# Gate and up product of the expert blocks with the weights as the fixed operand

### What is the reference?

```python
topk_idx, topk_w = _route(tokens, router_weight, router_bias)      # 4 of 32 experts
gate_vals = jax.nn.silu(jnp.einsum('th,eih->tei', tokens, gate_w)) # h 256, i 128
up_vals = jnp.einsum('th,eih->tei', tokens, up_w)
hidden_vals = gate_vals * up_vals
expert_out = jnp.einsum('tei,ehi->teh', hidden_vals, down_w)
sel = jnp.take_along_axis(expert_out, topk_idx[:, :, None], axis=1)
mixed = (sel * topk_w[:, :, None].astype(sel.dtype)).sum(1)
```

### What does the change do?

The gate and up product swaps its operands: the expert's weights become the fixed operand, the transposed rows stream. The inner rows then come out transposed, and the transpose of them and DVE's copy of it are gone. DVE copies each block's gate and up weights (128x512) into one of four buffers, up to four blocks ahead, and reads the block's weight address itself. The product has four instructions of 128 columns in place of two of 256. Its PSUM tiles rotate over four banks, and the order on TensorE is one block shorter.

```diff
+        WG = 4
+        wgu = [sb(f"wgu{u}", [P, DK * D]) for u in range(WG)]
...
-        def pe_gu(e, b, u, w):
+        def pe_gu(e, b, u):
             n = number(b, u)
             e.wait_ge(SEM["a_xbT"], n + 1)
-            after(e, SEM["v_hb"], n - 1)
-            for k in range(DK):
-                m = e.matmul(bank[2 + u % 2][:, 0:2 * EI], xbT[u % 2][:, k * P:(k + 1) * P],
-                             w_flat[:, bass.ds(w + k * D, D)], start=k == 0, stop=k == DK - 1)
+            e.wait_ge(SEM["v_wgu"], n + 1)
+            after(e, SEM["v_hb"], n - 3)
+            for h in range(2):
+                for k in range(DK):
+                    m = e.matmul(bank[2 + u % 4][:, h * P:(h + 1) * P], wgu[u % WG][:, k * D + h * EI:k * D + (h + 1) * EI],
+                                 xbT[u % 2][:, k * P:(k + 1) * P], start=k == 0, stop=k == DK - 1)
             m.then_inc(SEM["p_gu"], 1)
 
-        def pe_hbT(e, b, u):
+        def pe_down(e, b, u, w):
             n = number(b, u)
             e.wait_ge(SEM["v_hb"], n + 1)
-            transpose(e, bank[4 + u % 2][:, 0:P], hb[u % 2][:, :]).then_inc(SEM["p_hbT"], 1)
-
-        def pe_down(e, b, u, w):
-            n = number(b, u)
-            e.wait_ge(SEM["v_hbT"], n + 1)
             after(e, SEM["a_yb"], n - 1)
-            e.matmul(bank[6 + u % 2][:, 0:D], hbT[u % 2][:, :], w_flat[:, bass.ds(w + 2 * D, D)],
+            e.matmul(bank[6 + u % 2][:, 0:D], hb[u % 2][:, :], w_flat[:, bass.ds(w + 2 * D, D)],
                      start=True, stop=True).then_inc(SEM["p_down"], 1)
...
             for n in range(BLOCKS):
...
-                if left > 4:
-                    pe_xbT(e, b, u + 4)
                 if left > 3:
-                    pe_gu(e, b, u + 3, w[n + 3])
-                if left > 1:
-                    pe_hbT(e, b, u + 1)
+                    pe_xbT(e, b, u + 3)
+                if left > 2:
+                    pe_gu(e, b, u + 2)
                 pe_down(e, b, u, w.pop(n))
...
-        def vec_hbT(e, b, u):
+        def vec_wgu(e, b, u, w):
             n = number(b, u)
-            e.wait_ge(SEM["p_hbT"], n + 1)
-            after(e, SEM["p_down"], n - 1)
-            e.tensor_copy(hbT[u % 2][:, :], bank[4 + u % 2][:, 0:EI]).then_inc(SEM["v_hbT"], 1)
+            after(e, SEM["p_gu"], n - WG + 1)
+            e.tensor_copy(wgu[u % WG][:, :], w_flat[:, bass.ds(w, DK * D)]).then_inc(SEM["v_wgu"], 1)
...
+            e.wait_ge(SEM["ld_we"], 16 * nseq)
+            w = values(mybir.EngineType.DVE, 1, 0)
+            for n in range(WG):
+                vec_wgu(e, 0, n, w.pop(n))
...
             for n in range(BLOCKS):
                 b, u = n // UNROLL, n % UNROLL
                 left = BLOCKS - n
-                if left > 2:
-                    vec_hb(e, b, u + 2)
+                if n % UNROLL == 2 and left > 6:
+                    w.update(values(mybir.EngineType.DVE, 1, n + 6))
                 if left > 1:
-                    vec_hbT(e, b, u + 1)
+                    vec_hb(e, b, u + 1)
+                if left > WG:
+                    vec_wgu(e, b, u + WG, w.pop(n + WG))
                 if left > 2:
                     vec_idx(e, n + 2)
```

More of the change, by code:

```diff
@@ L34 @@
     "g_pow2", "g_row", "g_rs1", "g_rs2", "g_xc", "g_xc2", "ld_base", "ld_cT", "ld_const", "ld_qk", "ld_vo", "ld_w",
[L35 to L40, removed]
+    "ld_we", "ld_x", "ld_xT", "p_av1", "p_av2", "p_den", "p_down", "p_gu", "p_k", "p_out2", "p_pTa", "p_pTb",
+    "p_prT", "p_q", "p_rank", "p_router", "p_s1", "p_s2", "p_setup", "p_sg", "p_shout", "p_spread", "p_su", "p_sum",
+    "p_tab", "p_v", "p_vo", "p_x1T", "p_x2T", "p_xbT", "p_z", "st_base", "st_rowa", "st_rowb", "st_zrow", "v_acc",
+    "v_adr", "v_bk", "v_const", "v_fve", "v_h1", "v_hb", "v_hb1", "v_hs", "v_idx", "v_idx1", "v_key", "v_msel",
+    "v_mx", "v_mxa", "v_mxb", "v_nblk", "v_nmr", "v_o", "v_onehot", "v_own", "v_r", "v_rden", "v_rep", "v_route",
+    "v_setup", "v_sha", "v_shb", "v_sum", "v_tab", "v_ve1", "v_ve2", "v_wgu", "v_zrow",
     *(f"{n}{u}" for n in ("ld_f", "st_out") for u in range(STEPS)),
@@ L224, in build @@
         hb = [sb(f"hb{u}", [P, EI]) for u in range(2)]
-        hbT = [sb(f"hbT{u}", [P, EI]) for u in range(2)]
+        WG = 4
+        wgu = [sb(f"wgu{u}", [P, DK * D]) for u in range(WG)]
         yb = [sb(f"yb{u}", [P, D]) for u in range(YS)]
@@ L638, in pe_out @@
             bases(3)
-            e.wait_ge(SEM["v_hbT"], BLOCKS)
             bases(4)
@@ L763, in _ @@
             pe_xbT(e, 0, 1)
-            pe_gu(e, 0, 0, w[0])
+            pe_gu(e, 0, 0)
             pe_xbT(e, 0, 2)
[L766 to L769, removed]
+            pe_gu(e, 0, 1)
             for n in range(BLOCKS):
@@ L941, in act_gb @@
             after(e, SEM["v_hb"], n - 1)
-            e.activation(gb[u % 2][:, :], bank[2 + u % 2][:, 0:EI], ACT.Tanh, scale=0.5).then_inc(SEM["a_gb"], 1)
+            e.activation(gb[u % 2][:, :], bank[2 + u % 4][:, 0:EI], ACT.Tanh, scale=0.5).then_inc(SEM["a_gb"], 1)
         def act_yb(e, b, u):
@@ L999, in _ @@
             act_gb(e, 0, 1)
-            act_xbT(e, 0, 3)
-            act_gb(e, 0, 2)
             for n in range(BLOCKS):
@@ L1004, in _ @@
                 left = BLOCKS - n
-                if left > 4:
-                    act_xbT(e, b, u + 4)
                 if left > 3:
-                    act_gb(e, b, u + 3)
+                    act_xbT(e, b, u + 3)
+                if left > 2:
+                    act_gb(e, b, u + 2)
                 act_yb(e, b, u)
@@ L1241, in vec_hb @@
             e.wait_ge(SEM["a_gb"], n + 1)
-            e.scalar_tensor_tensor(hb1[u % 2][:, :], gb[u % 2][:, :], 1.0, bank[2 + u % 2][:, 0:EI],
+            e.scalar_tensor_tensor(hb1[u % 2][:, :], gb[u % 2][:, :], 1.0, bank[2 + u % 4][:, 0:EI],
                                    ALU.add, ALU.mult).then_inc(SEM["v_hb1"], 1)
             e.wait_ge(SEM["v_hb1"], n + 1)
-            after(e, SEM["p_hbT"], n - 1)
-            e.tensor_tensor(hb[u % 2][:, :], hb1[u % 2][:, :], bank[2 + u % 2][:, EI:2 * EI], ALU.mult)\
+            after(e, SEM["p_down"], n - 1)
+            e.tensor_tensor(hb[u % 2][:, :], hb1[u % 2][:, :], bank[2 + u % 4][:, EI:2 * EI], ALU.mult)\
                 .then_inc(SEM["v_hb"], 1)
@@ L1339, in _ @@
             vec_hb(e, 0, 0)
-            vec_hb(e, 0, 1)
-            vec_hbT(e, 0, 0)
             for n in range(BLOCKS):
```

### Where does the old version spend its time?

The page is one execution under the profiler, slowest core; times in us unless marked ns, Lnnn a source line. Parts: engine busy times, 40 slices in busy tenths (PEclk is TensorE's granted clock), DMA queues, the critical chain, the costliest instruction groups (busy, mean ns, idle before and its releaser), DMA issues.

```text
span 871.2 us, 23658 instructions
## 1 busy us (share of the span) xinstructions
PE 801.1 (92%) x7881; PEld 658.8 (76%) x7881; DVE 546.1 (63%) x2115; ACT 461.5 (53%) x1150; POOL 408.3 (47%) x501
## 2 busy tenths in 40 slices
PE   7778999999999999999999555899999999999885
PEld 6567788888888888888887444688888888887332
DVE  2244577887788787887788852355555555554366
ACT  1455566655665666655665111466666666665133
POOL 0200235464455546464545662455656555556123
PEclk9999999999999999999999875999999999999999
DMA  6472223243324322342331124855555555552996
GB/s 222 125 174 79 80 69 103 100 136 93 121 76 142 106 103 82 133 124 94 104 127 58 67 86 134 301 163 166 165 162 159 169 165 158 161 170 91 327 401 242
DMA packets 69654, 125.06 MB, mean 144 GB/s; under 512 B 9665, under 2 KB 43329, under 8 KB 69282
## 3 DMA queue, kind: packets, MB, share of 16 engines
q1 hardware_dynamic: 51394, 81.60, 30.3%
q0 software_dynamic: 13776, 37.77, 12.1%
q10 hardware_dynamic: 4368, 4.20, 1.4%
HBM read 73.16 MB, written 50.36 MB: 142 GB/s over the span
## 4 chain that ended last, share of the span: by engine, by line
PE 78%; DMA 6%; POOL 5%; issue 4%; SPq 4%; ACT 2%; DVE 1%; ACTq 0%; POOLq 0%; DVEq 0%
PE banks L584 15%; PE banks L274 11%; PE banks L597 7%; PE banks L393 4%; SPq L623 4%; PE banks L381 3%; PE banks L354 3%; PE banks L314 3%; PE banks L335 3%; PE banks L371 3%; PE banks L326 3%; PE banks L487 3%; PE banks L518 3%; PE banks L541 3%; PE banks L529 3%
## 5 line engine op out<-in xcount | busy, mean ns | idle before, releaser
L1431 POOL DMA_INDIRECT y<-yb_tile,idcol_tile x159 | 153.0, 962 | 123.6 <-ACT yb_tile L948 121.3
L584 PE MATMUL banks<-w_expert_tile,xbT_tile 128*128 x636 | 166.4, 385 | 3.9 <-ACT xbT_tile L786 3.9
L584 PEld LDWEIGHTS banks<-w_expert_tile,xbT_tile 128*128 128x128 f32 x636 | 109.9, 193 | 13.5 <-issue 4.9
L1259 DVE COPY hbT_tile<-banks 128x128 f32<-128x128 f32 x159 | 46.4, 292 | 117.2 <-PE banks L274 117.2
L1398 POOL DMA_INDIRECT routed<-row_tile,idx_tile x64 | 63.3, 989 | 85.0 <-PE banks L410 66.5
L948 ACT ACTIVATE yb_tile<-banks,rowsb_tile 128x256 f32<-128x256 f32 x159 | 75.4, 474 | 48.8 <-PE banks L597 41.5
L597 PE MATMUL banks<-w_expert_tile,hbT_tile 128*128 x318 | 95.7, 383 | 0.0
L1366 POOL TENSOR_TENSOR rs_tile<-ve_tile,half_neg_tile 128x2 f32<-128x2 f32 x16 | 11.5, 717 | 140.6 <-DVE ve_tile L1046 140.6
L1405 POOL DMA_INDIRECT routed<-row_tile,idx_tile x64 | 65.7, 1027 | 17.7 <-issue 17.7
L942 ACT ACTIVATE gb_tile<-banks 128x128 f32<-128x128 f32 x159 | 44.2, 278 | 55.5 <-PE banks L584 55.5
L786 ACT ACTIVATE xbT_tile<-banks 128x256 f32<-128x256 f32 x159 | 59.9, 377 | 25.5 <-PE banks L274 25.2
(11 more groups left out here) (205 smaller groups left out, 1847.0 us busy)
## 6 DMA issues: line engine op xcount, KB each, us to landing
rowsb_tile<-routed SPq DMA_DIRECT2D x159, 129.0 KB, 2.2
w_expert_tile<-y SPq DMA_DIRECT2D x15, 1024.0 KB, 16.6
w_expert_tile<-w_expert SPq DMA_DIRECT2D x16, 768.0 KB, 6.3
cT_tile<-ctxT SPq DMA_DIRECT2D x16, 384.0 KB, 3.4
routed<-zrow_tile SPq DMA_DIRECT2D x1, 4128.0 KB, 22.7
xT_tile<-xT SPq DMA_DIRECT2D x16, 256.0 KB, 3.2
x_sb_tile<-x SPq DMA_DIRECT2D x16, 256.0 KB, 3.5
base<-acc_sb_tile SPq DMA_DIRECT2D x16, 256.0 KB, 3.8
```

Source lines behind the costliest of these rows:

```text
L584: m = e.matmul(bank[2 + u % 2][:, 0:2 * EI], xbT[u % 2][:, k * P:(k + 1) * P], w_flat[:, bass.ds(w + k * D, D)], start=k == 0, stop=k == D ...
L1259: e.tensor_copy(hbT[u % 2][:, :], bank[4 + u % 2][:, 0:EI]).then_inc(SEM["v_hbT"], 1)
L1431: e.indirect_dma_start(y, bass.IndirectOffsetOnAxis(ap=idcol[n % ROWS][:, :], axis=0), yb[n % YS][:, :], None).then_inc(SEM[f"st_y{n % YS} ...
```

### How long did it take before?

| | before |
|---|---|
| median of 3 runs (lowest to highest) | 869.11 us (867.7 to 872.11) |
| the profiled execution: its time, its span | 873.37 us, 871.2 us |
| mean granted TensorE clock | 0.969 |
| busy share PE, PEld, DVE, ACT, POOL | 92%, 76%, 63%, 53%, 47% |
| chain that ended last, by engine | PE 78%, DMA 6%, POOL 5% |

### Did it help?

The edit saved 1.4% of the run time.

The changed kernel takes 857.88 us (median of four runs, 855.75 to 858.57) beside 870.0 us before (also four; the table ahead has three of them): ratio 0.9857, 95% interval 0.9825 to 0.9889, so about 12 us less (9.7 to 15.2). The profiled execution has a span of 855.7 us.

What follows compares the result with a forecast made beforehand. The prediction took TensorE's stream to bound the blocks: one transpose less and a product of 0.86 to 0.94 us save 0.03 to 0.12 us in each of 159 blocks, giving 851 to 864 us. Predicted 856 us, range 849 to 867.

Steps and rivals of the forecast that it cites:

- The sum: Blocks' stretch: a block costs 1.51 to 1.60 us, 0.03 to 0.12 less; 159 blocks save 5 to 18 us: 851 to 864.
- a leaning: Choice of the better half, 856 us, since the first piece of the attention part's group may hold a start-up wait.
- TensorE alone bounds the blocks: Middle of the blocks: the chain of waits runs through TensorE alone; its stream, 1.63 us per block, is the time.
- The transpose is worth 0.11 us a block: Each block on TensorE: three transposes take about 0.33 us; the change takes away one, 0.11 us.
- The product costs between 0.86 and 0.94 us, and rather in the lower half: Gate and up product in eight pieces: 0.94 us at the attention part's rate, 0.86 if weight loads hide wholly.
- The upper bound: New product at the rate of the attention part's sixteen pieces, 0.118 us each: 0.94 us.
- that row: Profile row of the attention part: 16 pieces of the new form start within 1.89 us, nothing idle between.
- DVE's copy is off the path: DVE in the blocks: busy 1.4 us a block with the new weight copy, under the new period.
- The bound for the copy: DVE's 512-element weight copy: at most the sum of two such tiles, 0.69 us.
- The slow case: DVE sets the pace at 1.73 us a block, copy 0.69, addresses and gaps 0.3: 885 us; slower had chance 0.12.
- copies run four blocks ahead: DVE in the blocks: busy 1.4 us a block, under the new period, so it runs four blocks ahead.

### Why was the prediction right?

The forecast was 856 us, 849 to 867, and faster by over 0.5%. Measured were 857.88 us beside 870.0, ratio 0.9857 (0.9825 to 0.9889). The sum gave 851 to 864 us; that 856 came within 2 us is in part luck, since it was picked inside that range by a leaning.

The main cause: TensorE's stream sets the pace of the blocks, without a gap before the change and after it, and the change takes one transpose of 0.108 us out of each of 159 blocks and puts back 0.026 us for cutting the product into eight pieces, each with its own weight load. A block went from 1.627 to 1.546 us, and 159 times the difference is 13.0 us.

- **TensorE alone bounds the blocks.** Right. A transpose put back into the changed kernel, which nothing waits for, brought the time to 874.85 us, above that of the kernel before. What the shorter chain between the engines saves is hidden.
- **The transpose is worth 0.11 us a block.** Right. The kernel before without the transpose and its copy took 852.72 us, 17.3 less.
- **The product costs between 0.86 and 0.94 us, and rather in the lower half.** Right, at 0.89. The upper bound came from sixteen pieces of the same form in the attention part, within 1.89 us. The forecast leaned to the lower half because that row may hold a start-up wait, and it did hold one: one of its records was 377 ns where the others were 275, and sixteen pieces of 0.111 with that 0.1 are 1.88 us. The kernel before with its product cut into 128-column pieces took 875.79 us, 5.7 more, for the extra pieces and their loads alone. With half of each weight piece loaded the pieces follow after 0.108 instead of 0.111 us, which speaks for the load as what stretches them; that run halved the output rows too, so this stays likely and not shown. The Trainium skill, page "TensorE: Matmul & The Clock Gate", section "LDWEIGHTS (loading the stationary operand)", gives columns / 1.2 ns, an estimate of 107 ns for 128; the 0.111 us spacing is near it, and at 256 columns a load of that length has room.
- **DVE's copy is off the path.** Right, and with more room than said. The bound for the copy was 0.69 us; it takes 0.42, and the next operation starts after 0.34. Without copies the kernel took 858.1 us, with two a block 856.34; only three made DVE the pace, at 1.62 us a block in the mean and 867.65 us. The slow case added 0.3 us a block for reading addresses and for gaps. With two copies DVE needs about 1.3 us a block, an estimate from that 1.62, and 0.3 more would have made it the pace at 1.6; the kernel did not become slower.
- **Not seen beforehand: what the order hangs on.** The forecast took for granted that copies run four blocks ahead. They do not: in the changed kernel a copy ends about 2.3 us, one and a half blocks, ahead of its product, because it stands behind the inner rows of an earlier block in DVE's order. That is enough here, but nothing in the forecast saw to it. With the changed kernel put into the longer order that the kernel before had, and two buffers of inner rows, DVE's multiply waits for the down product and holds up the copy behind it: 984.57 us. With four such buffers the same order took 857.49 us. The shorter order is no gain; it keeps two buffers enough.

### What carries over to other kernels?

Where one engine streams without a gap, a change is worth what it takes out of that engine's stream, and nothing that it takes from the others; price each instruction by the distance of starts, not by the length of its record. Swapping fixed and streamed operand to get a transposed result pays when the transpose costs more than the added pieces and weight loads: here 17.3 us against 5.7. Work put into an in-order engine "ahead of time" is only ahead if nothing before it in that engine's order waits for a late consumer.

### What did the hardware show beside that?

- Changing between weight loads of 64 and of 128 columns left the load path idle for 0.17 us each way: the kernel that loads only half of each weight piece took 904.0 us, though its pieces followed after 0.108 us in place of 0.111.
- On DVE independent operations overlap: float32 copies of 128x512 last 0.42 us and start 0.34 us apart, so that busy times add up to more than the engine's real need. For three copies a block, adding them had given 915 us, 47 more than the 867.65 measured.
- One load of 4 MB kept a scattered store from landing for 11.86 us in the changed kernel and 10.81 in the kernel before; in both TensorE went idle and came back at 1.2 GHz (granted clock 0.50). Cut into sixteen pieces the load made the changed kernel 851.4 us, a ratio of 0.9793 (0.9779 to 0.9806) to the kernel before.
